# Additions of a graph network spread over two chunks, and a rearranged prologue

**Profiler page.** One profiled execution on the slowest core, in us unless ns is written; L12 is line 12 of the kernel. 1 busy time (PEld: TensorE's weight loads), 2 busy tenths in 40 slices (PEclk: granted clock), 3 DMA queues, 4 the chain that ended last, 5 costly groups with the idle time before them and its releaser, 6 DMA issues.

```text
span 7091.4 us, 181713 instructions
## 1 busy us (share of the span) xinstructions
PE 6983.4 (98%) x53960; PEld 6425.2 (91%) x53960; DVE 6722.1 (95%) x10317; ACT 5403.2 (76%) x15726; POOL 5272.4 (74%) x5527
## 2 busy tenths in 40 slices
PE   7999999999999999999999999999999999999999
PEld 6999999999999899999999999989999999999998
DVE  8999999999999899999999999989999999999998
ACT  7777777777777677777777777767777777777776
POOL 5777777777777677777777777767777777777775
PEclk9999999999999999999999999999999999999999
DMA  2221111111121122222221112111112221112111
GB/s 66 32 32 32 32 32 32 32 33 32 32 32 32 31 32 32 32 32 32 33 32 32 32 32 32 32 30 32 32 32 32 32 33 32 32 32 32 32 32 31
DMA packets 620032, 232.56 MB, mean 33 GB/s; under 512 B 431106, under 2 KB 619055, under 8 KB 619732
## 3 DMA queue, kind: packets, MB, share of 16 engines
q1 hardware_dynamic: 444596, 186.77, 10.2%
q0 software_dynamic: 175392, 45.25, 9.7%
HBM read 225.53 MB, written 5.94 MB: 33 GB/s over the span
## 4 chain that ended last, share of the span: by engine, by line
PE 81%; DVE 12%; issue 4%; DVEq 2%; DMA 0%; ACT 0%; POOL 0%; POOLq 0%; ACTq 0%
PE ps_p L545 68%; PE ps_g L574 9%; DVE picked L956 4%; PE ps_g L592 2%; DVE zxs L979 2%; DVE zxs L983 2%; DVE hots_b L897 2%; DVEq L1004 1%; PE ps_g L590 1%; DVE masks L950 0%; DVE place_hot L1000 0%; DVE x_all L1024 0%; PE ps_p L665 0%; PE ps_p L667 0%; PE ps_p L597 0%
## 5 line engine op out<-in xcount | busy, mean ns | idle before, releaser
L449 POOL DMA_INDIRECT zxs<-h_table,src_s x5481 | 5216.4, 952 | 1730.3 <-issue 1680.7
L545 PE MATMUL ps_p<-h_split,hots_a 125*128 125x400 f32 x18792 | 3621.1, 348 | 13.3 <-ACT hots_a L713 12.5
L545 PEld LDWEIGHTS ps_p<-h_split,hots_a 125*128 125x128 f32 x18792 | 3380.9, 188 | 15.2 <-issue 6.9
L545 PE MATMUL ps_p<-h_split,hots_b 125*128 125x400 f32 x12528 | 2491.8, 351 | 0.0
L545 PEld LDWEIGHTS ps_p<-h_split,hots_b 125*128 125x128 f32 x12528 | 2230.9, 188 | 175.9 <-issue 175.0
L713 ACT ACTIVATE hots_a<-fars 125x1536 fp32r<-125x1536 f32 x783 | 1165.0, 1488 | 1567.7 <-PE ps_p L545 1567.6
L721 ACT ACTIVATE onehot<-iota,fact_s 128x32 f32<-128x32 f32 x9396 | 2069.6, 309 | 3.7 <-DMA fact_s<-x_all 3.7
L956 DVE TENSOR_TENSOR picked<-ps_p,masks 128x1200 f32<-128x1200 f32 (+1 forms) x1566 | 1870.2, 1194 | 44.0 <-issue 10.2
L704 ACT ACTIVATE fars<-code_s,rowpart_neg 125x384 f32<-125x384 f16 x3132 | 1663.0, 604 | 17.1 <-DMA code_s<-code_table 16.8
L983 DVE TENSOR_TENSOR zxs<-ps_g,zxs 128x1536 f32<-128x1536 f32 x783 | 1376.4, 1758 | 104.5 <-DMA zxs<-h_table,src_s 7.6
L970 DVE TENSOR_REDUCE zxs<-picked 128x48 f32<-128x1200 f32 x783 | 1098.8, 1403 | 80.8
(11 more groups left out here) (117 smaller groups left out, 913.0 us busy)
## 6 DMA issues: line engine op xcount, KB each, us to landing
code_s<-code_table SPq DMA_DIRECT2D x783, 156.2 KB
zxs<-h_table,src_s POOLq DMA_INDIRECT x5481
attr_s<-in_edge_attr SPq DMA_DIRECT2D x783, 48.0 KB
src_s<-in_src SPq DMA_DIRECT2D x783, 6.0 KB
fact_s<-facts_table SPq DMA_DIRECT2D x780, 9.0 KB
facts_table<-x_all SPq DMA_DIRECT2D x1, 2349.0 KB, 7.6
g_sum<-in_dst SPq DMA_DIRECT2D x1, 1566.0 KB, 6.8
h_table<-zxs SPq DMA_DIRECT2D x12, 125.0 KB
```

The source lines that it names most:

```text
L449: pool.indirect_dma_start(out=to, out_offset=None, in_=h_table, in_offset=bass.IndirectOffsetOnAxis(ap=rows[:, t:t + 1], axis=0)).then_inc ...
L545: last = mm(ps_p[:, bank, 0:PART * D], hot[:, m, k * P:(k + 1) * P], h_split[:, h, m, :], start=(m == 0 and h == 0), stop=(m == PARTS - 1 ...
```

**Starting point.**

| what | value |
|---|---|
| measured, median of 3 | 7084.6 us (7083.65 to 7095.41) |
| the profiled execution's own time, and its span | 7093.2 us, 7091.4 us |
| PE (TensorE) busy | 6983.4 us, 98% |
| DVE (VectorE) busy | 6722.1 us, 95% |
| ACT (ScalarE) busy | 5403.2 us, 76% |
| the chain that ended last | PE 81%, DVE 12%, issue 4%, DVEq 2% |
| PE's sum_step (L574), idle before it | 41.0 us, of it 30.5 until the product (DVE zxs L983) |
| prologue: load of x, first piece of the chain | 8.36 us |
| prologue: cast of the targets on DVE (L842) | 3.41 us |
| prologue: least and greatest of each run (L846, two calls) | 6.74 us |
| prologue: their reduction from PSUM (L857, 18 calls) | 3.66 us |
| prologue: last long wait, fill of x_all on ACT (L768) | starts at 78.75 us, 9.34 us |

**Reference program.**

```python
def _nnconv(x, src, dst, edge_attr, ew, eb, rw, rb):
    W = (edge_attr @ ew + eb).reshape(edge_attr.shape[0], x.shape[1], rw.shape[1])
    xj = x[src]
    msg = jnp.einsum('ei,eio->eo', xj, W)
    agg = jax.ops.segment_sum(msg, dst, num_segments=x.shape[0])
    return agg + x @ rw + rb

h = x                                   # here x is relu(layernorm(input))
for i in range(N_LAYERS - 1):           # N_LAYERS = 3
    h = _nnconv(h, src, dst, edge_attr, edge_w[i], edge_b[i], root_w[i], root_b[i])
    h = jax.nn.relu(_batchnorm(h, bn_gamma[i], bn_beta[i]))
h = jax.nn.relu(_nnconv(h, src, dst, edge_attr, edge_w[-1], edge_b[-1], root_w[-1], root_b[-1]))
return h @ pred_w + pred_b              # and the input x is added to it
```

**Modification.** The x additions of a round are made in two steps: chunk 0's in step j=0 as before, those of chunks 1 and 2 in step j=1, with s_xadd raised after the last. The base of each window is read just ahead of its addition. In the prologue, loads and the store of rows are split in a part whose number of rows is a multiple of 16 and a rest; ScalarE casts the targets; least and greatest are taken by two-operand operations over three columns; ends of runs lie side by side in PSUM and are reduced four at a time; ps_g is cleared so that ScalarE can copy all partitions of a turn in one call; ScalarE's first steps are reordered.

```diff
-        def ends_bank(n):
-            return ps_p[:, n // 4, n % 4 * P:(n % 4 + 1) * P]
+        even = lambda n: (slice(0, n - n % 16), slice(n - n % 16, n))
+        EVEN_ROWS, EVEN_BLOCK = even(ROWS), even(CBLOCK)
+        def ends_bank(m, k):
+            bank, at = (2 * m + k // 4, k % 4) if k < EB - 1 else (BANKS - 1, m)
+            return ps_p[:, bank, at * P:(at + 1) * P]
...
-            sp.dma_start(x_early, rows_of(x)).then_inc(s_x, 16)
+            for part in EVEN_ROWS:
+                sp.dma_start(x_early[part], rows_of(x)[part]).then_inc(s_x, 16)
...
+            act.wait_ge(s_dst, 16)
+            copy(facts[:, :, REL], dst_i).then_inc(s_prep, 1)
...
-                for g in groups(q):
-                    part = slice(g * GW, g * GW + D)
-                    last = copy(turn_nodes(q)[part].rearrange("q (p k) -> q k p", k=BCOLS),
-                                ps_g[part, q % SLOTS, 0:NB].rearrange("q (k p) -> q k p", k=BCOLS))
-                last.then_inc(s_turned, 1)
+                copy(turn_nodes(q).rearrange("q (p k) -> q k p", k=BCOLS),
+                     ps_g[0:rows(q), q % SLOTS, 0:NB].rearrange("q (k p) -> q k p", k=BCOLS)).then_inc(s_turned, 1)
...
+            v.memset(ps_g[:, :, 0:NB], 0.0).then_inc(s_blank, 1)
...
-            v.tensor_copy(rel, dst_i).then_inc(s_prep, 1)
...
-            for m, op in enumerate((ALU.min, ALU.max)):
-                v.tensor_reduce(chunk_ends[m].rearrange("p (c g) -> p c g", g=GROUPS), per_run, AX.X, op) \
-                    .then_inc(s_prep, 1)
+            for t in range(1, PER_G):
+                if t > 1:
+                    dve.wait_ge(s_ends, t - 1)
+                for m, op in enumerate((ALU.min, ALU.max)):
+                    ends = chunk_ends[m].rearrange("p (c g) -> p c g", g=GROUPS)
+                    last = v.tensor_tensor(ends, per_run[:, :, :, 0] if t == 1 else ends, per_run[:, :, :, t], op)
...
-                for n in range(m * EB, (m + 1) * EB):
-                    last = v.tensor_reduce(ends_col[:, n:n + 1], ends_bank(n)[0:BLOCK, :], AX.X, op)
+                for k in range(0, EB, 4):
+                    n, many = m * EB + k, min(4, EB - k)
+                    of = ps_p[0:BLOCK, 2 * m + k // 4, :].rearrange("b (n e) -> b n e", e=P) if many == 4 \
+                        else ends_bank(m, k)[0:BLOCK].unsqueeze(1)
+                    last = v.tensor_reduce(ends_col[:, n:n + many], of, AX.X, op)
...
-                def x_add_step(r, first):
-
-                    bases = [base_of(r * SLOTS + i) for i in range(SLOTS)]
-                    dve.wait_ge(s_agg, (r + 1) * SLOTS + done)
-                    if not first:
-                        dve.wait_ge(s_xadd, r + 1 + layer * ROUNDS)
-                    for i in range(SLOTS):
-                        at = x_all[i * GW:i * GW + D, bass.ds(bases[i], CW)]
+                def x_add_step(r, slots, bases):
+
+                    for i in slots:
+                        base = bases[i] if bases else base_of(r * SLOTS + i)
+                        if i == slots[0]:
+                            dve.wait_ge(s_agg, (r + 1) * SLOTS + done)
+                            dve.wait_ge(s_xadd, r + 1 + layer * ROUNDS)
+                        at = x_all[i * GW:i * GW + D, bass.ds(base, CW)]
                         last = v.tensor_tensor(at, at, ps_g[i * GW:i * GW + D, SLOTS - 1, G_X], ALU.add)
-                    last.then_inc(s_xadd, 1)
+                    if i == SLOTS - 1:
+                        last.then_inc(s_xadd, 1)
@@ DVE step(r, j, first, last)
                     if j:
                         add_step(r, j - 1, first)
+                        if j == 1 and not first:
+                            x_add_step(r - 1, range(1, SLOTS), None)
                     elif not first:
                         add_step(r - 1, SLOTS - 1, False)
-                        x_add_step(r - 1, False)
+                        x_add_step(r - 1, range(1), None)
```

More of the change, by code:

```diff
@@ L208, in gnn @@
         s_zero, s_start, s_half = sem("s_zero"), sem("s_start"), sem("s_half")
+        s_ends, s_blank = sem("s_ends"), sem("s_blank")
         w_src, w_attr, w_fact, w_gath, w_rows = (sem("w_src"), sem("w_attr"), sem("w_fact"), sem("w_gath"),
@@ L257, in tables @@
         def tables(layer):
-            return 16 * (1 + layer * TURNS)
+            return 16 * (2 + layer * TURNS)
         def splits(layer):
@@ L332, in load_codes @@
                   .then_inc(s_codes[j], 16)
-            sp.dma_start(x_early, rows_of(x)).then_inc(s_x, 16)
+            for part in EVEN_ROWS:
+                sp.dma_start(x_early[part], rows_of(x)[part]).then_inc(s_x, 16)
             for j in range(SLOTS):
                 load_src(one(j), j)
-            sp.wait_ge(s_x, 16)
+            sp.wait_ge(s_x, 32)
             sp.dma_start(dst_i, dst).then_inc(s_dst, 16)
-            sp.dma_start(src_i.rearrange("b (c e) -> b c e", c=CROWS),
-                         src_rows.rearrange("(b c) e -> b c e", c=CROWS)).then_inc(s_rowsrc, 16)
+            for part in EVEN_BLOCK:
+                sp.dma_start(src_i.rearrange("b (c e) -> b c e", c=CROWS)[part],
+                             src_rows.rearrange("(b c) e -> b c e", c=CROWS)[part]).then_inc(s_rowsrc, 16)
             sp.dma_start(cols_i, src_cols).then_inc(s_rowsrc, 16)
@@ L350, in _ @@
             sp.wait_ge(s_rows, 1)
-            sp.dma_start(rows_of(h_table), h_rows).then_inc(s_table, 16)
+            for part in EVEN_ROWS:
+                sp.dma_start(rows_of(h_table)[part], h_rows[part]).then_inc(s_table, 16)
             sp.wait_ge(s_code, 1)
@@ L509, in _ @@
             pe.wait_ge(s_const, 6)
+            pe.wait_ge(s_blank, 1)
             pe.wait_ge(s_rows, 1)
@@ L525, in _ @@
                 m, k = n // EB, n % EB
-                last = nc.tensor.transpose(ends_bank(n)[0:BLOCK, :], chunk_ends[m][:, k * BLOCK:(k + 1) * BLOCK],
+                last = nc.tensor.transpose(ends_bank(m, k)[0:BLOCK, :], chunk_ends[m][:, k * BLOCK:(k + 1) * BLOCK],
                                            ident[:])
@@ L532, in _ @@
             for n in range(2 * EB):
-                last = mm(ends_bank(n)[:, 0:BLOCK], ones[0:BLOCK, :], ends_diag[:, n, :], start=True, stop=True)
+                last = mm(ends_bank(n // EB, n % EB)[:, 0:BLOCK], ones[0:BLOCK, :], ends_diag[:, n, :], start=True, stop=True)
             last.then_inc(s_ends_b, 1)
@@ L780, in _ @@
                                          scale=0.0).then_inc(s_clear, 1)
+                    far_step(0, 1, True)
+                    hot_a_step(0, 1, True)
                     dist_step(0, 0, True)
                     onehot_step(0, 0)
-                    far_step(0, 1, True)
                 edge_step(0, 0, True)
-                hot_a_step(0, 1, True)
+                if layer > 0:
+                    hot_a_step(0, 1, True)
                 rounds(act, step)
@@ L817, in _ @@
             dve.sem_inc(s_xadd, 1)
-            dve.wait_ge(s_x, 16)
+            v.memset(ps_g[:, :, 0:NB], 0.0).then_inc(s_blank, 1)
+            dve.wait_ge(s_x, 32)
             wide = lambda t: t[:].unsqueeze(2).to_broadcast([ROWS, COLS, D])
@@ L837, in _ @@
             v.tensor_scalar(h_rows, h_rows, 0.0, None, ALU.max).then_inc(s_rows, 1)
-            dve.wait_ge(s_dst, 16)
             rel = facts[:, :, REL]
-            v.tensor_copy(rel, dst_i).then_inc(s_prep, 1)
             dve.wait_ge(s_prep, 1)
             per_run = rel.rearrange("p c (g t) -> p c g t", t=PER_G)
-            for m, op in enumerate((ALU.min, ALU.max)):
-                v.tensor_reduce(chunk_ends[m].rearrange("p (c g) -> p c g", g=GROUPS), per_run, AX.X, op) \
-                    .then_inc(s_prep, 1)
+            for t in range(1, PER_G):
[4 more added lines that the diff above has]
+                    last = v.tensor_tensor(ends, per_run[:, :, :, 0] if t == 1 else ends, per_run[:, :, :, t], op)
+                    if t == PER_G - 1:
+                        last.then_inc(s_prep, 1)
+                if t < PER_G - 1:
+                    last.then_inc(s_ends, 1)
             by_part = (1.0 / PART, -(PART - 1) / (2.0 * PART), ALU.mult, ALU.add)
-            dve.wait_ge(s_rowsrc, 32)
+            dve.wait_ge(s_rowsrc, 48)
             v.tensor_scalar(code_f, src_i, *by_part).then_inc(s_code_steps, 1)
@@ L904, in _ @@
             ends_flat = ends_row.rearrange("p m r -> p (m r)")
[L905 to L908, removed]
+            for m in range(2):
+                for k in range(0, EB, 4):
+                    n, many = m * EB + k, min(4, EB - k)
+                    of = ps_p[:, 2 * m + k // 4, :].rearrange("p (q c) -> p q c", c=P) if many == 4 \
+                        else ends_bank(m, k).unsqueeze(1)
+                    last = v.tensor_copy(ends_flat[:, n * BLOCK:(n + many) * BLOCK].rearrange("p (q c) -> p q c", q=many),
+                                         of[:, :, 0:BLOCK])
             last.then_inc(s_prep, 1)
@@ L1058, in _ @@
```

(5 more changed lines are left out.)

**Effect.** Change in run time: +5.2%.

The changed kernel takes 7453.0 us (median of 4, 7451.5 to 7453.7) against 7084.1 us (median of 4, 7083.5 to 7095.4): 369 us more. Over the single runs the ratio is 1.0516 (95% interval 1.0498 to 1.0535). The clock granted to TensorE is 0.996 in both profiled runs.

A forecast was written before the change was run, and what follows sets the result against it. The loop decides, with TensorE nearly always busy in rounds of 26.42 us; a ring 1.48 us longer over 258 rounds adds 382 us, the prologue about -7 us: forecast 7460 us, range 7370 to 7540.

The forecast's parts named there:

- a ring of 27.9 us: Loop: VectorE's late x additions, ScalarE up to g_copy, then TensorE's places and picks form a cycle of 27.9 us per round.
- ScalarE's 4.9 us: ScalarE in the loop: distance calls, hots_a, one-hot and g_copy behind edge_step, 6.66 us less 1.75 idle.
- a copy held back by some 5 us: ScalarE's edge_step for chunk 2: waiting for s_xadd, it runs at about 3012.5 instead of 3007.45.
- One leg of the ring: VectorE in the loop: from a hots_b pick's end to the last x addition, 14.1 us.
- The loss per round: Loop: 27.9 us against 26.42 us, 1.48 us more, times 258 rounds +382 us.
- The prologue's term of -7 us: Prologue: cast of 3.41 us leaves VectorE, reductions shrink some 3, first load perhaps 1; about -7 us.
- The other side: Loop: slack absorbs ScalarE's wait, so 30 us of product waits and 7 of prologue go: 7050 us; faster 8%.

**Why the prediction was right, and where it missed.**

The main cause is a wait that the change closed into a ring. ScalarE copies the attributes of a round's third chunk only once s_xadd says that the x additions of the round before are done. With two of them moved into the step of the second chunk, behind VectorE's product, ScalarE stood still for 4.87 us in each of 258 rounds, and the copy of the sums that stands behind it in its list (g_copy) came 1.4 us late for TensorE. Rounds of 26.41 to 26.50 us became rounds of 27.91. With the additions left in place and only the signal moved, the kernel took 7430.2 us, against 7074.7 us with both in place and 7453.0 us as changed.

- The forecast of 7460 us was 7 us above the measured 7453.0. It stood on a ring of 27.9 us, measured 27.91; on ScalarE's 4.9 us from its copy of the attributes to the end of g_copy, measured 4.8, with 0.1 more in the handovers and 0.1 more in TensorE's place; and on a copy held back by some 5 us (from 3007.45 to about 3012.5 of the profile before), measured 4.87. All of it was read from one round of the kernel before, by asking who waits on the signal that moves and what stands behind that wait in the engine's order.
- One leg of the ring was drawn wrongly, and its start was misnamed: the pick of hots_b from which it counted is that of chunk 0. It let VectorE's work run without a pause for 14.1 us from there to the last x addition. After the change that stretch takes 14.06 us (3007.14 to 3021.20), but VectorE isn't the one that fills it: it had stood still 0.95 us until 3007.27 and pauses another 0.33 us before 3016.28, both times for TensorE's picks. Having less to do in the first step, it reaches them early, and the chain goes through TensorE's 9.1 us up to the end of chunk 1's pick (3016.24) and then VectorE's 4.96. VectorE's own work in the stretch is 13.6 us; that the other way fills it up to the forecast 14.1 is luck.
- The loss per round was reckoned from 26.42 us, the round of the first layer. The later layers took 26.45 and 26.50, so the loop lost 377 us and not 382.
- The prologue's term of -7 us was too small. Its last long wait begins 10.7 us earlier, at 68.08. The cast left VectorE as forecast (3.41 us). The load of x fell from 8.36 to 5.23 us where 1 us was guessed. Least and greatest of runs gained nothing (6.73 us for four two-operand calls, 6.74 for two reductions) and the reduction from PSUM only 0.8 (2.89 for 3.66), where 3 us were expected of the two. TensorE's transposes, 3.62 us in the chain before, took 2.18, which shortened VectorE's wait for them. Alone, the prologue gives a ratio of 0.9981 (0.9972 to 0.9991).
- The Trainium skill states in "DMA: Bandwidth & Descriptors", section "Why a DMA increments its semaphore by 16 and not by 1", that a copy goes over the largest number of DMA engines, up to 16, that divides its slowest dimension. By that rule 125 rows go over 5 engines and 112 over 16. The load's 8.36 and 5.23 us agree with it in direction; no run here changed the load alone.
- The other side said that the spreading would give back the 30 us in which TensorE waited for the product, if ScalarE's wait were absorbed. ScalarE's wait was not absorbed, and the gain isn't there without it either. With ScalarE's copy moved out of the way the kernel took 7302.6 us, and with a gather of each chunk left out as well 7080.9 us, with 30.1 us of the same waits, against 20.9 us in the kernel with its additions together. The likely reason, which no run isolates, is that what a step less in chunk 0 gives VectorE, a step more in chunk 1 takes.
- GpSimd was left out of the prediction. It did no harm to the number, since the changed kernel without one of seven gathers took 7456.8 us. It would have spoilt a forecast of the kernel with ScalarE's copy moved out of the way by some 228 us.

Why the gathers are held only over the hots_b calls behind a single x addition is not settled. In the kernel with ScalarE's copy moved, all 258 of these steps hold a gather, and of its other 525 hots_b steps one does. The four calls take 1.12 to 1.13 us there. They start no closer together than where no gather runs beside them: 0.26, 0.53 and 0.79 us behind the first in both cases. In most of the other steps a call starts late instead, the four take up to 1.39 us, and the gather beside them its 0.94.

**What to carry to other kernels.**

Before moving work on one engine, list who waits on its signals, and in each waiter's list what stands behind that wait: the price of a late signal is what the next engine needs from behind it, not the work that moved. Add up the ring from rows of the profile of before; if it is longer than the round, the difference times the rounds is the forecast. And look at engines that wait for nothing but "issue": here GpSimd, whose 21 gathers fill 26.2 us of a round of 26.4, became the limit when the ring was open and one gather a round was held for another 0.4 to 1.3 us.

**What the runs showed of the hardware.**

GpSimd's gathers were held over VectorE's hots_b calls (one SBUF tensor, 125x256, f16 in) in the step behind a single x addition. Between 2000 and 2900 us of the changed kernel and of the one with ScalarE's copy moved, those that began 0.11 us or more ahead of such a step ended 0.13 us after its four calls (a start 0.45 us ahead of the step, 1.70 us long, over calls of 1.12). Those that started from 0.09 us ahead of it to 0.42 us into it took 1.73 to 2.24 us and ended 1.03 us after the calls, nearly as if they had begun there; with a start 0.10 us ahead both came about. Undisturbed ones took 0.94. With rounds that GpSimd fills, this raised the gathers' mean from 953 to 999 ns and their sum from 5223 to 5476 us, 253 us for a kernel 228 us slower.

The Trainium skill says of this in "SBUF — State Buffer", section "SBUF: two separate sides", that VectorE in a 2-port mode and GpSimd share a pair of ports under an exclusive lock, held for a whole instruction, and in the section "A bandwidth-pool intuition that's wrong (but worth ruling out)" that a DMA issued from GpSimd beside a VectorE tensor_copy is blocked until about 115 ns after VectorE's end. The trace agrees where the gather began early enough, with 0.13 us behind four instructions in a row. But most gathers over a hots_b step were not held, for instance this one, 0.21 us ahead of a step at 3008.00 in the kernel with ScalarE's copy moved behind g_copy:

```profile
3007.79 0.94 POOL L459 DMA_INDIRECT zxs<-h_table,src_s  x1 [0.30 <-issue]
```
